# Down projection of a fused FFT mixer and FFN by Strassen's scheme, with the sums of H on GpSimd

## The diff under test

The down projection of a step took one block of 128 hidden channels for four token tiles. Now a step takes two blocks (j and j + 6) for two token tiles, so that H, W and the output form 2x2 blocks, and Strassen's scheme gives the output by seven products of 192 columns instead of eight. The first six steps of a batch do token tiles 0 and 1, the last six tiles 2 and 3. The sums of W are formed once in the prologue; five sums of H are formed in every step by GpSimd, rounded to f16 by ScalarE, and their low part is taken by DVE. The seven products gather in four PSUM banks, two in one; the first matmul of a pair is 384 columns wide, with zeros for the second. DVE combines them into x1 at the end of each half batch, in seven operations. For images 1 to 3 the H-DFT takes three chunks of 128 channels where it took four of 96, with a shuffle for each chunk. x1's statistics, normalising, split and transpose are listed one step sooner, or half a step for the start.

```diff
@@ constants
+PROD_ORDER = (M5, M4, M3, M2, M7, M6, M1)
+PLACE = {M5: 0, M4: 1, M3: 2, M2: 3, M7: 4, M6: 5, M1: 6}
+FREED_BY = {M5: 3, M4: 3, M3: 4, M2: 4, M7: 6, M6: 6, M1: 7}
@@ fixed(n): x1's work in the slots
-        out[7 + new, 1] = [(AG, nxt, 0)]
-        out[8 + new, 1] = [(NX, nxt, 0)]
-        out[9 + new, 0] = [(XH, nxt, 0)]
-        out[9 + new, 1] = [(XT, nxt, 0)]
+        out[6 + new, 1] = [(AG, nxt, 0)]
+        out[7 + new, 1] = [(NX, nxt, 0)]
+        out[8 + new, 0] = [(XH, nxt, 0)]
+        out[8 + new, 1] = [(XT, nxt, 0)]
@@ GpSimd
+            def sum_h(c):
+                i = c % GBUF
+                pool.wait_ge(gelu_done, 2 * c + 2)
+                if c >= GBUF:
+                    pool.wait_ge(h_lo, 2 * (c - GBUF + 1))
+                h, g = h32[i], hsum[i]
+                pool.tensor_tensor(g[:, M1 - 2], h[:, 0, 0], h[:, 1, 1], ALU.add).then_inc(h_summed, 1)
+                pool.tensor_tensor(g[:, M6 - 2:M7 - 1], h[:, :, 1], h[:, :, 0], ALU.subtract).then_inc(h_summed, 1)
+                pool.tensor_tensor(g[:, M5 - 2:M2 - 1], h[:, 0], h[:, 1], ALU.add).then_inc(h_summed, 1)
...
-            for key in sorted(AT):
-                for i in AT[key]:
-                    work(i)
+            for n in range(NBATCH):
+                for m in range(MT):
+                    for i in AT[n, m, 0]:
+                        work(i)
+                    sum_h(n * MT + m)
+                    for i in AT[n, m, 1]:
+                        work(i)
@@ DVE
+                own = h32_4[c % GBUF][:, 0:4:3]
+                dve.tensor_scalar(h16[i][:, 0, 0:2], own, up[:, 2:3], None, ALU.mult).then_inc(h_hi, 1)
                 dve.wait_ge(h_hi, c + 1)
+                dve.scalar_tensor_tensor(h16[i][:, 1, 0:2], own, up[:, 2:3], h16[i][:, 0, 0:2],
                                          ALU.mult, ALU.subtract).then_inc(h_lo, 1)
+            def split_sums(c):
+                i = c % HBUF
+                dve.wait_ge(hsum_hi, c + 1)
+                dve.scalar_tensor_tensor(h16[i][:, 1, 2:N_PROD], hsum[c % GBUF], up[:, 2:3], h16[i][:, 0, 2:N_PROD],
+                                         ALU.mult, ALU.subtract).then_inc(h_lo, 1)
+            def final(half_batch):
...
+                for i, (needs, by, part, to) in enumerate((
+                        (4, minus, acc[:, 0:4:3], same), (4, plus, acc[:, 0:2], cross), (4, plus, acc[:, 1:3], same),
+                        (4, plus, acc[:, 2:4], cross), (6, minus, acc[:, 4], out4[:, 0]), (6, plus, acc[:, 5], out4[:, 3]),
+                        (7, plus, acc[:, 6:7].to_broadcast([P, 2, CH]), same))):
+                    dve.wait_ge(down_done, start + needs)
+                    if i >= 2:
+                        dve.wait_ge(out_done, end + (i if i == N_FINAL - 1 else i - 1))
+                    dve.scalar_tensor_tensor(to, part, by, to, ALU.mult, ALU.add).then_inc(out_done, 1)
...
-                    split_h(n, m)
+                    split_h(n * MT + m)
+                    split_sums(n * MT + m)
                     if m == 1 and n >= 1:
-                        final(n - 1)
+                        final(2 * n - 1)
+                    if m == MH + 1:
+                        final(2 * n)
@@ ScalarE
+            def sums_high(c):
+                i = c % HBUF
+                act.wait_ge(h_summed, 3 * c + 3)
+                if c >= HBUF:
+                    act.wait_ge(down_done, (c - HBUF + 1) * N_PROD)
+                act.activation(h16[i][:, 0, 2:N_PROD], hsum[c % GBUF], ACT.Copy, scale=up[:, 2:3]).then_inc(hsum_hi, 1)
...
-                    act.activation(h32[m % HBUF], bank[0][:, 0:NT], ACT.Gelu, bias=bin_sb[:, m:m + 1],
-                                   scale=down[:, 0:1]).then_inc(gelu_done, 1)
+                    for a in range(2):
+                        if c >= GBUF and a == 0:
+                            act.wait_ge(h_lo, 2 * (c - GBUF) + 1)
+                            act.wait_ge(h_summed, 3 * (c - GBUF + 1))
+                        act.activation(h32[c % GBUF][:, a].rearrange("p t n -> p (t n)"), bank[0][:, a * 2 * P:(a + 1) * 2 * P],
+                                       ACT.Gelu, bias=bin_sb[:, j + a * MH:j + a * MH + 1],
+                                       scale=down[:, 0:1]).then_inc(gelu_done, 1)
                     for half in range(2):
                         for i in AT[n, m, half]:
                             work(i)
...
+                        if half == 0:
+                            sums_high(c)
@@ TensorE, hdft
+                width = gf_width[hdfts(g)]
...
-                    mm = product(out_u[:, u], cols2[:, u, :, q * PAIR:(q + 1) * PAIR],
+                    mm = product(out_u[:, u], cols2[:, u, :, q * width:(q + 1) * width],
@@ TensorE, mm_up
-                    mm = pe.matmul(bank[0][:, 0:NT].rearrange("p (t n) -> p t n", t=TPB), w[:, k, hid], xa[:, s, :, k],
-                                   start=(i == 0), stop=(i == last))
+                for a in range(2):
+                    hid = slice((j + a * MH) * P, (j + a * MH + 1) * P)
+                    for i in range(3 * KT):
+                        k, part = i // 3, i % 3
+                        w, s = ((win_hi, 0), (win_hi, 1), (win_lo, 0))[part]
+                        mm = pe.matmul(bank[0][:, a * 2 * P:(a + 1) * 2 * P].rearrange("p (t n) -> p t n", t=2),
+                                       w[:, k, hid], xa[:, s, 2 * th:2 * th + 2, k], start=(i == 0), stop=(i == last))
@@ TensorE, mm_down
-                pe.wait_ge(h_lo, c + 1)
-                for t in range(TPB):
-                    if m == 0 and n >= 1:
-                        pe.wait_ge(out_done, (n - 1) * TPB + t + 1)
+                pe.wait_ge(h_lo, 2 * c + 2)
+                for o in PROD_ORDER:
+                    if j == 0 and half_batch >= 1:
+                        pe.wait_ge(out_done, (half_batch - 1) * N_FINAL + FREED_BY[o])
+                    opens, at = j == 0 and PLACE[o] % 2 == 0, PLACE[o]
...
                     for part in range(3):
                         s, w = ((0, wout_hi), (0, wout_lo), (1, wout_hi))[part]
-                        mm = pe.matmul(bank[2 + t][:, 0:C], h16[m % HBUF][:, s, t * P:(t + 1) * P], w[:, m],
-                                       start=(m == 0 and part == 0), stop=(m == MT - 1 and part == 2))
+                        dst, moving = acc[:, at], w[:, j, o]
+                        if opens and part == 0 and o != M1:
+                            dst, moving = acc[:, at:at + 2], wout_hi_all[:, o::MH * N_PROD - o]
+                        mm = pe.matmul(dst, h16[c % HBUF][:, s, o], moving, start=opens and part == 0, stop=closes and part == 2)
```

More of the change, by code:

```diff
@@ L35 @@
 HBUF = 3
+GBUF = 2
+MH = MT // 2
+CH = C // 2
+N_PROD = 7
+M3, M4, M1, M6, M7, M5, M2 = range(N_PROD)
+PROD_ORDER = (M5, M4, M3, M2, M7, M6, M1)
+PLACE = {M5: 0, M4: 1, M3: 2, M2: 3, M7: 4, M6: 5, M1: 6}
+FREED_BY = {M5: 3, M4: 3, M3: 4, M2: 4, M7: 6, M6: 6, M1: 7}
+N_FINAL = 7
 W_STEPS = KT * MT // 4
@@ L40 @@
 W_TOP = 512.0
-H_TOP = 16384.0
+H_TOP = 8192.0
 Y_SCALE = 2.0 ** 8
@@ L121, in prologue @@
         if s >= 6:
-            spare += [(WO, i, 0) for i in range((s - 6) * 6, (s - 5) * 6)]
+            spare += [(WO, i, 0) for i in range((s - 6) * 4, (s - 5) * 4)]
         n = len(items)
@@ L142, in prologue, with hdfts, hdft_count @@
     return out
+def hdfts(g):
+    return CCH if g < PER_IMG else KT
+def hdft_count(g, q):
+    return g * CCH + q + 1 if g < PER_IMG else PER_IMG * CCH + (g - PER_IMG) * KT + q + 1
+SHUFFLES = (((0, 0, 0, BS), (1, BS, 0, BS), (2, 2 * BS, 0, 32)),
+            ((2, 0, 32, 16), (3, 16, 0, BS), (4, 64, 0, BS), (5, 112, 0, 16)),
+            ((5, 0, 16, 32), (6, 32, 0, BS), (7, 80, 0, BS)))
+SHUFFLE_FOR_L1 = (0, 1, 2, 2)
 def uses(kind):
@@ L226, in slots @@
             n = b * PER_IMG + i
-            for kind, parts in ((XL, 1), (ST, 1), (NM, 1), (WD, 2), (YS, 1), (CL, 1), (HD, 4), (SH, 2), (L1, 4), (LO, 4),
+            for kind, parts in ((XL, 1), (ST, 1), (NM, 1), (WD, 2), (YS, 1), (CL, 1), (HD, KT), (SH, KT), (L1, 4), (LO, 4),
                                 (L2, 4), (IH, 2), (VS, 2)):
@@ L365, in metaformer @@
         up = sb("up", [P, 3])
-        down = sb("down", [P, 2])
+        down = sb("down", [P, 3])
         inv = sb("inv", [P, 3])
@@ L401, in metaformer @@
         v3 = region_in[:, 2 * x16_size:2 * x16_size + TPB * C].rearrange("p (t c) -> p t c", t=TPB)
[L402 to L405, removed]
+        x3s = region_in[:, 2 * x16_size:2 * x16_size + TPB * C].bitcast(F16).rearrange("p (s t c) -> p s t c", s=2, t=TPB)
+        h32 = [region_out[:, i * NT:(i + 1) * NT].rearrange("p (a t n) -> p a t n", a=2, t=2) for i in range(GBUF)]
+        h32_4 = [region_out[:, i * NT:(i + 1) * NT].rearrange("p (q n) -> p q n", q=4) for i in range(GBUF)]
+        hsum_at = GBUF * NT
+        hsum = [region_out[:, hsum_at + i * g_size:hsum_at + (i + 1) * g_size].rearrange(
+            "p (o n) -> p o n", n=P) for i in range(GBUF)]
```

(88 more changed lines are left out.)

142 lines of the change are left out of this document (81 added, 61 removed).

## The computation

```python
x = x + conv(ln_c(x))     # rfft2 over the image; per block of 48 channels (8 blocks) two complex layers:
                          # o1 = gelu(xf @ w1 + b1), o2 = softshrink(o1 @ w2 + b2, 0.01); then irfft2
t = x as tokens [4, 4096, 384]
h = gelu(ln_t(t) @ in_weight.T + in_bias)     # 384 -> 1536
t = t + h @ out_weight                        # 1536 -> 384
```

## Where the time went without the edit

| | before |
|---|---|
| median of the runs, us | 2107.54 |
| the profiled execution's own time, us | 2110.6 |
| its span, us | 2108.8 |
| TensorE busy | 1998.4 us, 95% |
| VectorE (DVE) busy | 1187.8 us, 56% |
| ScalarE (ACT) busy | 855.7 us, 41% |
| GpSimd (POOL) busy | 166.7 us, 8% |
| mean granted TensorE clock | 0.981 |
| chain that ended last: TensorE's share | 84%, of it up matmuls (L1307) 33%, down matmuls (L1319) 33% |
| TensorE busy from 420 to 2000 us | 1561.8 of 1580 us |

### Profiler output for the unedited kernel

One profiled execution on the slowest core, in us unless ns is written; L12 is line 12 of the kernel. 1 busy time (PEld: TensorE's weight loads), 2 busy tenths in 40 slices (PEclk: granted clock), 3 DMA queues, 4 the chain that ended last, 5 costly groups with the idle time before them and its releaser, 6 DMA issues.

```text
span 2108.8 us, 34482 instructions
## 1 busy us (share of the span) xinstructions
PE 1998.4 (95%) x13732; PEld 1114.9 (53%) x13732; DVE 1187.8 (56%) x2370; ACT 855.7 (41%) x1417; POOL 166.7 (8%) x293
## 2 busy tenths in 40 slices
PE   3685999999999999999999999999999999999999
PEld 1564445555555446556555456555555545555554
DVE  7577675556556675455566555555445444545543
ACT  6566554444443444344455334344344222222221
POOL 2235120000000120000011000000000000000000
PEclk8798999999999999999999999999999999999999
DMA  8766363433334563243443344332333222222320
GB/s 270 207 192 182 123 202 98 121 97 95 100 100 114 165 181 85 91 128 110 112 140 121 105 120 124 87 94 84 104 98 91 61 60 61 60 60 60 72 64 31
DMA packets 236428, 235.66 MB, mean 112 GB/s; under 512 B 118232, under 2 KB 227946, under 8 KB 236268
## 3 DMA queue, kind: packets, MB, share of 16 engines
q1 hardware_dynamic: 234644, 233.43, 38.8%
q10 hardware_dynamic: 1624, 0.03, 0.0%
HBM read 106.79 MB, written 75.50 MB: 86 GB/s over the span
## 4 chain that ended last, share of the span: by engine, by line
PE 84%; DMA 4%; SPq 3%; DVE 3%; ACT 2%; issue 2%; POOL 1%; DVEq 0%; ACTq 0%; POOLq 0%
PE bank L1307 33%; PE bank L1319 33%; PE bank L1155 9%; PE bank L1219 4%; PE bank L1145 4%; DMA l1in<-gf 2%; SPq L538 2%; DMA region_in<-x3s 1%; SPq L610 1%; DVE stats L744 1%; ACT stage_x L990 1%; ACT x3s L1084 0%; SPq L528 0%; DVE y L793 0%; POOL rstd L671 0%
## 5 line engine op out<-in xcount | busy, mean ns | idle before, releaser
L1319 PE MATMUL bank<-wout_hi,region_out 128*128 128x384 f16 x3072 | 813.7, 327 | 1.8 <-DVE x L926 1.8
L1307 PE MATMUL bank<-region_in,win_hi 128*128 128x512 f16 x2304 | 688.4, 380 | 21.0 <-DMA region_in<-x3s 19.2
L1129 ACT ACTIVATE region_out<-bank,bin_sb,down 128x512 f32<-128x512 f32 x384 | 298.1, 776 | 763.1 <-PE bank L1307 761.8
L1319 PE MATMUL bank<-wout_lo,region_out 128*128 128x384 f16 x1536 | 500.9, 326 | 0.0
L1319 PEld LDWEIGHTS bank<-wout_hi,region_out 128*128 128x128 f16 x3072 | 300.2, 98 | 269.6 <-issue 73.0
L1307 PE MATMUL bank<-region_in,win_lo 128*128 128x512 f16 x1152 | 438.0, 380 | 0.0
L917 DVE TENSOR_SCALAR region_out<-region_out,up 128x512 f16<-128x512 f32 x384 | 183.8, 479 | 297.9 <-ACT region_out L1129 297.8
L1307 PEld LDWEIGHTS bank<-region_in,win_hi 128*128 128x128 f16 x2304 | 217.2, 98 | 245.5 <-issue 30.0
L919 DVE SCALAR_TENSOR_TENSOR region_out<-region_out,up 128x512 f16<-128x512 f32 x384 | 288.5, 751 | 13.7
L1319 PEld LDWEIGHTS bank<-wout_lo,region_out 128*128 128x128 f16 x1536 | 150.6, 98 | 90.0 <-issue 0.3
L1307 PEld LDWEIGHTS bank<-region_in,win_lo 128*128 128x128 f16 x1152 | 112.8, 98 | 136.9 <-issue 1.4
(11 more groups left out here) (92 smaller groups left out, 1537.0 us busy)
## 6 DMA issues: line engine op xcount, KB each, us to landing
x<-x_dram SPq DMA_DIRECT2D x34, 768.0 KB, 4.8
spectrum_w<-y SPq DMA_DIRECT2D x32, 768.0 KB, 5.3
cols<-spectrum_w SPq DMA_DIRECT2D x64, 384.0 KB, 4.5
l1in<-gf SPq DMA_DIRECT2D x256, 96.0 KB, 2.6
inverse_h<-y SPq DMA_DIRECT2D x62, 384.0 KB
region_in<-inverse_h SPq DMA_DIRECT2D x62, 384.0 KB
out_dram<-x SPq DMA_DIRECT2D x31, 768.0 KB, 3.6
stage_x<-x_dram SPq DMA_DIRECT2D x29, 768.0 KB, 5.8
```

What stands on the lines that cost most here:

```text
L1129: act.activation(h32[m % HBUF], bank[0][:, 0:NT], ACT.Gelu, bias=bin_sb[:, m:m + 1], scale=down[:, 0:1]).then_inc(gelu_done, 1)
L1307: mm = pe.matmul(bank[0][:, 0:NT].rearrange("p (t n) -> p t n", t=TPB), w[:, k, hid], xa[:, s, :, k], start=(i == 0), stop=(i == last))
L1319: mm = pe.matmul(bank[2 + t][:, 0:C], h16[m % HBUF][:, s, t * P:(t + 1) * P], w[:, m], start=(m == 0 and part == 0), stop=(m == MT - 1 and ...
```

## Measured

The kernel now needs 15.5% more time.

The changed kernel takes 2433.39 us, the median of 4 runs (2432.44 to 2436.51); the kernel before took 2106.93 us beside it. The ratio is 1.1552, with a 95% interval of 1.1532 to 1.1572: 326 us slower, far above the range given.

The account below looks back on a forecast made before the run. TensorE was taken to bound the FFN's steps; 75 us saved against 60 us lost (waits of 40 and 17, tail 3) gave -15 us, about 2092 us. Range 2040 to 2145; faster 0.53, same 0.08, slower 0.39.

Parts of the forecast that it names:

- What TensorE saves: FFN steps and H-DFT: cheaper matmuls save 59 us over 384 steps and 16 us, together 75 us.
- The H-DFT in three chunks: H-DFT: three chunks in place of four save twelve 128-column matmuls in each of 24 groups, 16 us.
- The longer chain behind the up projection: FFN step: Gelus, GpSimd's sums, ScalarE's rounding and DVE's difference end 4.5 us after the up matmuls.
- The wait at the end of a half batch: Half batch's end: TensorE waits 2.5 us 16 times in the last image (40 us), 0.35 us 48 times elsewhere (17 us).
- strongest way to the other side: GpSimd late with the sums, DVE and ScalarE block: 1.2 us more per half batch, about 2170 us, likelier 2135; slower 0.39.

## Afterwards

### Why the prediction was wrong

The prediction was 2092 us (2040 to 2145) and slightly faster; measured were 2433 us. The direction was wrong, and the waits were far too small.

**What TensorE saves: about right.** The forecast was 75 us, 59 of them from the FFN's steps. Measured were 1.73 us for the 21 down matmuls of a step, as forecast, and 1.97 us for its 18 up matmuls; the account of the profile (busy time less the time lost to the clock, an estimate) gives 74 us. The H-DFT in three chunks, forecast at 16 us, made the kernel some 12 us faster when it was run with the earlier statistics and without Strassen's scheme. The Trainium skill, "TensorE: Matmul & The Clock Gate", section "Wait — 56ns, not 53.3ns?", states N columns at 2.4 GHz plus about 2.5 ns from start to start; by this, an estimate, the 192 columns take 82.5 ns, and the trace agrees with 1.73 us / 21 = 82.4 ns.

**The longer chain behind the up projection: right in kind, short in size.** The forecast had DVE's low part of the sums end 4.5 us after the up matmuls; it was 5.13 us in a step of the last image. GpSimd's three sums took 2.06 us by their means where 1.8 were taken, and ScalarE's rounding 0.83 where 0.65 were. DVE's own split, forecast without any price for GpSimd beside it, took 0.65 and 0.83 us while GpSimd worked, against 0.34 and 0.48 us where it didn't. The Trainium skill, "SBUF — State Buffer", section "Who interferes with whom", states that a DVE instruction with two SBUF inputs contends with a GpSimd instruction that reads SBUF; the trace agrees, as the 0.83 against 0.48 us are such an instruction.

**The wait at the end of a half batch: the step that failed first.** The mechanism was named, DVE's final sums standing behind the chain, but sized at 2.5 us for each of 16 waits in the last image and 0.35 us for each of 48 in the others, 57 us in all. Measured were 158.5 us: in the last image alternately 4.7 and 3.4 us, 64 us in 16 waits, and in the others 2.4 us for each of 40 waits, 95 us where 17 were taken. The forecast let side work fill the gap, and it did not; a likely reason, which no run tests, is that side work delays DVE as well as TensorE. Nor did it count what stands in the chain at the middle of a batch, where GpSimd computes x1's square roots (1.26 us) ahead of the sums. Final sums put ahead of the low part cut this wait to 24.4 us and the time to 2332 us (1.103 of before against 1.155), so this wait and what hung on it are about a third of the loss.

**The clock: not in the prediction.** After many of the pauses TensorE came back at 1.2 GHz: behind a pause of 4.69 us it ran at half clock for about 3.2 us, 1.6 us lost. Over the kernel the granted clock fell from 0.981 to 0.936, 116 us of the span by the estimate of (1 - clock) x span, more than all the matmuls saved. A wait was priced at its length only.

**Everything else behind the chain: hardly in the prediction.** It was the "strongest way to the other side", GpSimd late and DVE and ScalarE blocked, but priced at 2135 to 2170 us. In the changed kernel the up matmuls waited 54 us for Gelu (1.7 before) and L1 29 us for its shuffles (19.5 before). With two of GpSimd's three sums left out, 1.6 us of the chain, the kernel took 2296.5 us; with the final sums put first as well 2234.9 us.

**The prologue: missed.** The first up matmul started at 235.9 us instead of 210.6. GpSimd now forms the sums of W, with ScalarE's rounding between its own two parts, and ended this at 211.1 us instead of 188.5. x1's first normalising, which started at 225.7 us instead of 201.4, stood over 12 us behind that in both kernels, so it did not wait for W itself; what came late was image 0's own mixer, whose last layer ended on DVE at 209.1 us instead of 184.6. Its work on ScalarE and GpSimd stands in line with the splitting of W, and this is the likely cause; it is read from the two traces alone, and no run tested it.

The main cause of the 326 us is the chain that the sums of H on GpSimd put behind the up projection, together with the order in which DVE takes the final sums behind it. This is shown for the larger part: with two of the three sums left out the ratio fell from 1.155 to 1.086, with DVE's order turned round as well to 1.057, 63% of the loss. How much of the effect of the left-out sums is their time in the chain and how much is DVE running faster beside them stays open. Letting ScalarE and DVE handle the sums of the step before did not hide the chain: the kernel still took 2367 us, since DVE was the one that came late.

What stays over, about 120 us above the kernel before, is not shown by a run. By the two traces, whose spans differ by 127 us, 22 us of it are the prologue, 86 us stand in the three images with side work, where TensorE still waited 39 us for Gelu and 31 us for L1's shuffles (1.7 and 12.0 before), and 19 us in the last image. There DVE works about 9 us with hardly a gap at the turn in the middle of a batch, on seven final sums of 3.56 us (a whole batch needed four of 2.19 us) and on x1's normalising, which the change moved right behind them. Putting x1's statistics back where they were in the changed kernel did not help: 2484 us, since the transposes and Gelus then came late. A rival for this rest is untested: the scheme left only two buffers for the sums of H, for which GpSimd stood 177 us in the changed kernel, and fewer buffers for H and for the normalised x1 than before.

### What to carry to other kernels

A saving on the busiest engine counts only if every other engine's part still ends in time: after putting a new stage between two engines, write down the time from the matmul to the last operand, then look at what stands behind that stage in each in-order queue, above all what frees accumulators. Price a pause of TensorE at more than its length, since the matmuls behind it may run at half clock. And prefer a scheme whose combining work is small: here some 74 us of matmuls were bought with 457 us more of DVE's busy time, 364 us more of ScalarE's and 767 us more of GpSimd's.

### What the runs showed of the hardware

The length of a pause alone did not tell whether the clock fell: in the changed kernel's last image it stayed at 1.00 behind a pause of 3.44 us and was 0.50 behind one of 4.69 us, while with two of the sums left out and the final sums first it fell to 0.50 about 1 us after a pause of 2.24 us, ahead of which TensorE had been busy without a gap from 1898 to 1912 us.

In the changed kernel's whole trace DVE's two operations of the split, on 256 elements a partition, took 616 and 823 ns in the mean where more than half of the operation lay beside GpSimd's sums, and 341 and 484 ns elsewhere.

A GpSimd addition or subtraction of f32 took 473 ns for 128 elements a partition and 749 to 840 ns for 256: by the first two means, an estimate, about 0.2 us whatever the size and 2.2 ns for each element.
